# Last unit of the last layer in two halves of 196 columns, with a bank of sums for each half

**Profile.** How to read it: one execution, slowest core, us unless ns; L and a number is a source line. 1 busy time by engine, 2 the same in 40 slices (tenths; PEclk the granted TensorE clock), 3 DMA queues, 4 the chain that set the end, 5 groups by cost and what they waited for, 6 DMA issues and landing times.

```text
span 141.1 us, 3652 instructions; the slowest of 8 cores (140.3 to 141.1 us)
## 1 busy us (share of the span) xinstructions
PE 125.8 (89%) x1544; PEld 71.1 (50%) x1544; DVE 86.0 (61%) x209; ACT 71.6 (51%) x145; POOL 31.1 (22%) x48
## 2 busy tenths in 40 slices
PE   5996698998888889999998969999898979999980
PEld 3643476666334344445445947433377656444540
DVE  6289933084920066685975371693896963699962
ACT  4547860065364669784874444452211841875500
POOL 8728700000000000000000890100193004660000
PEclk9999999999999999999999999999999999999999
DMA  4899950000000000000000000000000000254001
GB/s 120 191 245 323 294 209 5 0 5 2 2 0 5 0 0 0 0 0 0 5 0 0 5 0 5 0 0 5 0 0 0 2 5 5 64 150 132 5 0 57
DMA packets 4367, 6.48 MB, mean 46 GB/s; under 512 B 944, under 2 KB 3104, under 8 KB 4352
## 3 DMA queue, kind: packets, MB, share of 16 engines
q1 hardware_dynamic: 3888, 5.64, 14.2%
q0 software_dynamic: 288, 0.60, 1.5%
q10 hardware_dynamic: 176, 0.02, 0.1%
HBM read 4.85 MB, written 0.20 MB: 36 GB/s over the span
## 4 chain that ended last, share of the span: by engine, by line
PE 74%; DVE 13%; ACT 6%; issue 3%; DMA 2%; DVEq 0%; ACTq 0%
PE psum L708 24%; PE psum L931 7%; PE psum L526 4%; PE psum L889 3%; PE psum L834 3%; PE psum L538 2%; PE psum L787 2%; PE psum L920 2%; PE psum L646 2%; PE psum L1027 2%; PE psum L939 2%; PE psum L532 2%; PE psum L976 2%; PE psum L813 2%; DMA qk_weights<-qk 2%
## 5 line engine op out<-in xcount | busy, mean ns | idle before, releaser
L708 PE MATMUL psum<-keys_and_wv_then_pairs,w_w 128*64 128x392 f32 (+4 forms) x144 | 25.5, 506 | 1.3 <-DVE keys_and_wv_then_pairs L1216 1.1
L475 POOL TENSOR_SCALAR map_c<-keys_and_wv_then_pairs,vectors 32x392 f32<-32x392 f32 (+1 forms) x8 | 6.9, 864 | 61.2 <-DVE keys_and_wv_then_pairs L1253 60.6
L708 PEld LDWEIGHTS psum<-keys_and_wv_then_pairs,w_w 128*64 128x64 f32 x144 | 11.6, 135 | 14.4 <-issue 11.4
L538 PE MATMUL psum<-idle_zeros 128*128 128x256 bf16 x86 | 13.8, 297 | 1.1 <-DVE table_warmer L1081 1.1
L931 PE MATMUL psum<-reached,act_tables 128*32 128x392 f16 (+2 forms) x288 | 12.4, 306 | 0.8 <-ACT argument L1646 0.8
L708 PE MATMUL psum<-keys_and_wv_then_pairs,w_dw 128*64 128x336 f32 (+2 forms) x48 | 8.6, 506 | 2.2 <-DVE keys_and_wv_then_pairs L1187 1.1
L538 PEld LDWEIGHTS psum<-idle_zeros 128*128 128x128 bf16 x86 | 7.9, 105 | 5.2 <-issue 2.8
L1239 DVE TENSOR_SCALAR keys_and_wv_then_pairs<-psum,vectors 64x392 f32<-64x392 f32 (+5 forms) x15 | 8.2, 547 | 2.3 <-PE psum L708 2.2
L931 PEld LDWEIGHTS psum<-reached,act_tables 128*32 128x32 f16 x288 | 6.3, 96 | 5.8 <-DVE reached L1385 1.6
L1572 ACT ACTIVATE keys_and_wv_then_pairs<-psum,vectors 64x392 f32<-64x392 f32 (+5 forms) x15 | 7.8, 517 | 2.9 <-PE psum L708 2.7
L1586 ACT ACTIVATE keys_and_wv_then_pairs<-psum 64x392 f32<-64x392 f32 (+5 forms) x15 | 6.5, 434 | 4.5 <-PE psum L708 4.2
(11 more groups left out here) (208 smaller groups left out, 236.7 us busy)
## 6 DMA issues: line engine op xcount, KB each, us to landing
w_l<-pack_l SPq DMA_DIRECT2D x1, 704.0 KB, 10.5
weighted<-argument SPq DMA_DIRECT2D x6, 98.0 KB, 2.7
weighted<-argument POOLq DMA_DIRECT2D x6, 98.0 KB, 3.0
w_dw<-pack_dw SPq DMA_DIRECT2D x2, 256.0 KB, 8.3
w_gate<-pack_gate SPq DMA_DIRECT2D x1, 464.0 KB, 7.6
x_windows<-xw SPq DMA_DIRECT2D x2, 196.0 KB, 3.0
x_parity<-xp SPq DMA_DIRECT2D x1, 392.0 KB, 5.3
near_products<-xq SPq DMA_DIRECT2D x1, 392.0 KB, 6.6
```

What stands on the lines that cost most here:

```text
L475: nc.gpsimd.tensor_scalar(inner(PC, r0, nr)[at:at + 32], src[:, first:first + nr, 1 + q:1 + q + SIDE - 1:2], V[lanes, VCOL["vb"]:VCOL["vb" ...
L538: nc.tensor.matmul(psum[:, bk, 0:IDLE], zeros[:, 0:128], zeros[:, :], start=True, stop=True)
L708: mm = nc.tensor.matmul(psum[MAIN[h], bk, 0:n * SIDE], w[:, x, h, :], maps[h][:, span(h, first, n, entries), x:x + SIDE], start=(x == 0 an ...
```

**Old kernel.**

| what | value |
|---|---|
| time, median of 3 runs | 142.96 us (142.76 to 143.12) |
| time of the profiled execution | 143.03 us |
| span of its slowest core (core 2) | 141.1 us |
| spans of all cores | 140.3 to 141.1 us |
| mean granted TensorE clock, by core | 0.993 to 1.000 |
| TensorE matmul busy | 125.8 us (89%) |
| VectorE busy | 86.0 us (61%) |
| ScalarE busy | 71.6 us (51%) |
| GpSimd busy | 31.1 us (22%) |
| chain that ended last | PE 74%, DVE 13%, ACT 6%, issue 3%, DMA 2% |

**Reference program.**

```python
def wsilu(x):
    xh = x.astype(jnp.float16)
    idx = jnp.clip(jnp.searchsorted(_BK, xh, side='left') - 1, 0, _A.shape[0] - 1)
    quad = _A[idx] * xh * xh + _B[idx] * xh + _C[idx]
    y = jnp.where(xh < _BK[0], 0.0, jnp.where(xh >= _BK[-1], xh, quad))
    return y.astype(x.dtype)

h = wsilu(conv1x1(x, dc0_w, dc0_b))
h = conv1x1(depthwise3x3(h, dc2_w, dc2_b), dc3_w, dc3_b)
out = h + x
f = wsilu(conv1x1(out, ffn0_w, ffn0_b))        # 128 channels: four units of 32
f1, f2 = jnp.split(f, 2, axis=1)
f = conv1x1(f1 + f2, ffn2_w, ffn2_b)
return (f + out + x) * quant_step
```

**Patch.** Sums B and C of unit 5 are each kept in two banks, one for columns 0 to 195 and one for 196 to 391, and every matmul on them becomes two of 196 columns, the second straight behind the first (sum A stays whole). t1, t3 and the two closing sums are then made half by half, with a wait for each half. ScalarE seeds C in two halves, the second after unit 4's t3, whose bank it takes over. The second half of unit 4's projection is moved from ahead of unit 5's sum of t3 to behind it.

```diff
@@ -128,10 +128,18 @@
 A_BANK, B_BANKS, C_BANKS = 0, [5, 6], [7, 1]
 SET_ORDER = [0, 1, 3, 2]
 OUT_CHUNKS = [(0, CROWS // 2), (CROWS // 2, CROWS // 2)]
+LAST_B_BANKS, LAST_C_BANKS = [6, 3], [1, 5]
 
 
 def unit_width(u):
     return HALF * D_CHUNKS[u][1] if u < FIRST_F else CW
+
+
+def unit_parts(u, banks, last_banks):
+
+    if u < UNITS - 1:
+        return [(banks[u % len(banks)], slice(0, unit_width(u)))]
+    return [(last_banks[k], slice(HALF * r0, HALF * (r0 + nr))) for k, (r0, nr) in enumerate(OUT_CHUNKS)]
 
 
 def starts(u):
@@ -924,21 +932,32 @@
                 g = F_ORDER[u - FIRST_F]
                 return W["f0"][:, 128 * g:128 * (g + 1)]
 
-            def table(u, coef, bk, s):
-
-                n = unit_width(u)
+            def table(u, coef, parts, s):
+
                 for j in range(4):
-                    mm = nc.tensor.matmul(psum[32 * j:32 * j + 32, bk, 0:n], tab[:, coef, s, :],
-                                          masks[:, u % 2, s, j, 0:n], start=(coef < 2 and s == SET_ORDER[0]),
-                                          stop=(coef == 0 and s == SET_ORDER[-1]), skip_group_check=True)
+                    for bk, c in parts:
+                        mm = nc.tensor.matmul(psum[32 * j:32 * j + 32, bk, c], tab[:, coef, s, :],
+                                              masks[:, u % 2, s, j, c], start=(coef < 2 and s == SET_ORDER[0]),
+                                              stop=(coef == 0 and s == SET_ORDER[-1]), skip_group_check=True)
                 return mm
 
-            def add16(src, bk, u):
-                n = unit_width(u)
+            def add16(src, bk, u, c):
                 for j in range(4):
-                    mm = nc.tensor.matmul(psum[32 * j:32 * j + 32, bk, 0:n], ident16[:, 32 * j:32 * j + 32],
-                                          src[:, u % 2, 0:n], start=False, stop=True, skip_group_check=True)
+                    mm = nc.tensor.matmul(psum[32 * j:32 * j + 32, bk, c], ident16[:, 32 * j:32 * j + 32],
+                                          src[:, u % 2, c], start=False, stop=True, skip_group_check=True)
                 return mm
+
+            def a_parts(u):
+
+                return [(A_BANK, slice(0, unit_width(u)))]
+
+            def b_parts(u):
+
+                return unit_parts(u, B_BANKS, LAST_B_BANKS)
+
+            def c_parts(u):
+
+                return unit_parts(u, C_BANKS, LAST_C_BANKS)
 
             def slopes(u, sets):
 
@@ -947,30 +966,33 @@
                         pe.wait_ge(S["mask_set"], DVE_SETS * u + s + 1)
                     else:
                         pe.wait_ge(S["sign_set"], u + 1)
-                    mm = table(u, 0, A_BANK, s)
+                    mm = table(u, 0, a_parts(u), s)
                     if s == SET_ORDER[-1]:
                         mm.then_inc(S["a_mm"], 1)
-                    table(u, 1, B_BANKS[u % 2], s)
+                    table(u, 1, b_parts(u), s)
 
             def close_b(u):
-                pe.wait_ge(S["t1_ready"], u + 1)
-                add16(t1, B_BANKS[u % 2], u).then_inc(S["b_mm"], 1)
+                for k, (bk, c) in enumerate(b_parts(u)):
+                    pe.wait_ge(S["t1_ready"], u + 1 + k)
+                    add16(t1, bk, u, c).then_inc(S["b_mm"], 1)
 
             def close_c(u):
-                pe.wait_ge(S["t3_ready"], u + 1)
-                add16(t3, C_BANKS[u % 2], u).then_inc(S["c_mm"], 1)
+                for k, (bk, c) in enumerate(c_parts(u)):
+                    pe.wait_ge(S["t3_ready"], u + 1 + k)
+                    add16(t3, bk, u, c).then_inc(S["c_mm"], 1)
 
             def constants(u):
 
-                pe.wait_ge(S["seeded"], u + 1)
+                pe.wait_ge(S["seeded"], u + 1 + (1 if u == UNITS - 1 else 0))
                 for s in SET_ORDER:
-                    table(u, 2, C_BANKS[u % 2], s)
-
-            def project(u):
+                    table(u, 2, c_parts(u), s)
+
+            def project(u, halves=(0, 1)):
 
                 n = u - FIRST_F
                 g = F_ORDER[n]
-                for k, (r0, nr) in enumerate(OUT_CHUNKS):
+                for k in halves:
+                    r0, nr = OUT_CHUNKS[k]
                     pe.wait_ge(S["f_ready"], u + 1 + (k if u == UNITS - 1 else 0))
                     for j in range(4):
                         mm = nc.tensor.matmul(psum[32 * j:32 * j + 32, F2_BANKS[k], 0:nr * HALF],
@@ -1001,12 +1023,12 @@
                     pe.wait_ge(S["mask_set"], s + 1)
                 else:
                     pe.wait_ge(S["sign_set"], 1)
-                mm = table(0, 0, A_BANK, s)
+                mm = table(0, 0, a_parts(0), s)
             mm.then_inc(S["a_mm"], 1)
             constants(0)
             pe.wait_ge(S["rep_dve"], 4)
             for s in SET_ORDER:
-                table(0, 1, B_BANKS[0], s)
+                table(0, 1, b_parts(0), s)
             close_b(0)
             pe.wait_ge(S["xh_ready"], 2)
             slopes(1, SET_ORDER[:2])
@@ -1071,8 +1093,9 @@
                 slopes(u, SET_ORDER[2:])
                 constants(u)
                 close_b(u)
-                project(u - 1)
+                project(u - 1, (0,) if u == UNITS - 1 else (0, 1))
             close_c(UNITS - 1)
+            project(UNITS - 2, (1,))
             project(UNITS - 1)
 
         @block.vector
@@ -1386,32 +1409,33 @@
                                             ALU.is_ge).then_inc(S["mask_set"], 1)
 
             def times_a(u):
-                n = unit_width(u)
                 if u != FIRST_F:
                     dve.wait_ge(S["xh_ready"], u + 1 if u < FIRST_F else u)
                 dve.wait_ge(S["a_mm"], u + 1)
-                nc.vector.scalar_tensor_tensor(t1[:, u % 2, 0:n], psum[:, A_BANK, 0:n], first_a, xh[:, u, 0:n],
-                                               ALU.add, ALU.mult).then_inc(S["t1_ready"], 1)
+                for _, c in unit_parts(u, B_BANKS, LAST_B_BANKS):
+                    nc.vector.scalar_tensor_tensor(t1[:, u % 2, c], psum[:, A_BANK, c], first_a, xh[:, u, c],
+                                                   ALU.add, ALU.mult).then_inc(S["t1_ready"], 1)
 
             def times_b(u):
-                n = unit_width(u)
-                dve.wait_ge(S["b_mm"], u + 1)
-                nc.vector.scalar_tensor_tensor(t3[:, u % 2, 0:n], psum[:, B_BANKS[u % 2], 0:n], first_b, xh[:, u, 0:n],
-                                               ALU.add, ALU.mult).then_inc(S["t3_ready"], 1)
+                for k, (bk, c) in enumerate(unit_parts(u, B_BANKS, LAST_B_BANKS)):
+                    dve.wait_ge(S["b_mm"], u + 1 + k)
+                    nc.vector.scalar_tensor_tensor(t3[:, u % 2, c], psum[:, bk, c], first_b, xh[:, u, c],
+                                                   ALU.add, ALU.mult).then_inc(S["t3_ready"], 1)
 
             def finish(u):
-                dve.wait_ge(S["c_mm"], u + 1)
+                if u < UNITS - 1:
+                    dve.wait_ge(S["c_mm"], u + 1)
                 if u < FIRST_F:
                     r0, nr = D_CHUNKS[u]
                     nc.vector.scalar_tensor_tensor(inner(PA, r0, nr), rows(xh[:, u, 0:nr * HALF]), BREAKS[0],
                                                    rows(psum[:, C_BANKS[u], 0:nr * HALF]), ALU.is_ge, ALU.mult
                                                    ).then_inc(S["f_ready"], 1)
                     return
-                for r0, nr in OUT_CHUNKS if u == UNITS - 1 else [(0, CROWS)]:
-                    c = cols(r0, nr)
+                for k, (bk, c) in enumerate(unit_parts(u, C_BANKS, LAST_C_BANKS)):
+                    if u == UNITS - 1:
+                        dve.wait_ge(S["c_mm"], u + 1 + k)
                     nc.vector.scalar_tensor_tensor(fout[:, u - FIRST_F, c], xh[:, u, c], BREAKS[0],
-                                                   psum[:, C_BANKS[u % 2], c], ALU.is_ge, ALU.mult
-                                                   ).then_inc(S["f_ready"], 1)
+                                                   psum[:, bk, c], ALU.is_ge, ALU.mult).then_inc(S["f_ready"], 1)
 
             copy_in(0, "d0b4")
             make_masks(0, [0, 1, 2])
@@ -1635,10 +1659,13 @@
 
             def seed_constant(u):
 
-                n = unit_width(u)
                 if u >= 2:
                     act.wait_ge(S["f_ready"], u - 1)
-                nc.scalar.copy(psum[:, C_BANKS[u % 2], 0:n], vcol("c0").to_broadcast([128, n])).then_inc(S["seeded"], 1)
+                for k, (bk, c) in enumerate(unit_parts(u, C_BANKS, LAST_C_BANKS)):
+                    if k == 1:
+                        act.wait_ge(S["t3_ready"], u)
+                    nc.scalar.copy(psum[:, bk, c], vcol("c0").to_broadcast([128, c.stop - c.start])
+                                   ).then_inc(S["seeded"], 1)
 
             def argument_out(u, at, args):
                 act.wait_ge(S["h_mm"], args)
```

**After the run.** About level: a run takes 0.42% less time than it did.

The changed kernel took 142.40 us (median of 20 runs, 142.04 to 142.94) against 142.99 us of the kernel before (median of 20 runs, 142.63 to 143.53). The ratio is 0.9958, with a 95% interval of 0.9947 to 0.9968: faster by 0.59 us in the medians, and by 0.46 to 0.76 us over the interval.

A forecast was written before the change was run, and what follows sets the result against it. The prediction took a chain of VectorE and TensorE, taking turns from t1 to the projection, to set the end. With the projection 0.55 us earlier and the stores unchanged, 142.96 - 0.55 = 142.4 us, range 142.1 to 143.3.

The forecast's parts named there:

- The mechanism: Unit 5's chain from t1 to the projection: halves let VectorE and TensorE overlap, projection at 136.41 instead of 136.97.
- The moved half of the projection: Unit 4's second half projection, some 0.33 us, fits in TensorE's gap before unit 5's projection.
- The tables' halved matmuls: The sums' own matmuls on TensorE, halved to 196 columns, should cost nothing extra.
- The time at which TensorE comes free: Ahead of unit 5's first closing sum: TensorE free near 134.95, so that sum starts there instead of 135.13.
- The rival of neighbours on the same columns: 64 halved matmuls run one behind the other, 41 ns each instead of 20: end 0.8 us later, 143.8 us; slower given 0.18.
- the term behind it: Unit 5's projection starts 0.55 us earlier; y_out halves and stores follow unchanged, so the whole gain reaches the end.

**Why the prediction was right, and where one step was wrong.**

**The mechanism: right, and it is the cause of the gain.** Forecast was that the last unit's chain (t1, its sum into B, t3, its sum into C, `ffn_act`), in which VectorE and TensorE took turns, would overlap on two halves. With both halves and their banks VectorE's y_out, behind the projection, starts 2.71 us after t1 instead of 3.14 us, 0.43 us earlier on every core. With sums B and C each kept in one bank for both halves, so that VectorE waited for both halves of a sum before it read one, y_out started at 3.11 us, and the kernel took 143.11 us against 143.01 us: the halving alone brought 0.03 us. So 0.40 of the 0.43 us come from VectorE working on one half while TensorE sums the other, for which this kernel used a second bank.

The Trainium skill, page "PSUM — Partial Sum Buffer", section "PSUM bank collisions raise a hardware error", says that two engines may not touch one bank in the same 32 partitions at the same time, even at different columns. No run here shows that; overlap within one bank was for that reason not tried.

**The moved half of the projection: right, though its size was misread.** The second half of unit 4's projection was said to fit into TensorE's idle time behind the sum of t3. With the halves kept and the projection put back whole ahead of that sum, the sum of t3 started 0.15 us later and y_out stood at 2.85 us; with the move alone, without halves, y_out stood at 3.15 us, as before within 0.01 us, and the time was 143.03 against 143.01 us. So the move is worth 0.14 us with the halves, a part of the 0.40 us above, and nothing without: whole, the sum waited for VectorE anyhow. The 0.33 us named for the half is not half of a row of the projection (0.84 or 0.87 us, so about 0.43 us) but 8 float32 matmuls at 41 ns, the rate of 48 of them in 2.20 us. It fitted all the same: the weights that follow the moved half still waited 0.25 us for `ffn_act`.

**The tables' halved matmuls: right within 0.03 us.** The halved matmuls that sum the coefficient tables over the masks were said to cost nothing extra. TensorE's last run ahead of the closing sum, 8 whole and 48 halved matmuls, held it for 1.40 us; 32 whole ones, in the kernel with one bank for each sum, held it for 1.37 us.

**The time at which TensorE comes free: wrong by 0.10 us.** The step said that TensorE would come free 0.44 us after the start of t1 (near 134.95), that is 1.28 us after its run of 32 matmuls began at 133.67 and 0.07 us after the last four of them start, at 134.88. But the matmuls start in fours 0.17 us apart, and the next start is a whole 0.17 us behind the last four. So 32 whole matmuls hold TensorE 1.37 us, on every core of the kernel with one bank for each sum, where the first closing sum starts 0.53 or 0.54 us after t1. In the kernel before this was hidden, as t1 was ready only after that (the closing sum started at 135.13); with halves it is what the first closing sum waits for (its weights are loaded at 135.24, its matmuls start at 135.33). Together with the 0.03 us above it makes the 0.13 us by which the first closing sum came late, 0.57 us after t1 instead of 0.44. All later steps kept their forecast distances within 0.02 us, so the tail (from t1 to y_out) gained 0.43 us instead of 0.55 us.

**The rival of neighbours on the same columns: rightly held back.** By this rival the two halves of a matmul, neighbours on the same 32 columns of the array, would run one behind the other, and the kernel would become slower, 143.8 us. The four parities of one half put ahead of the four of the other, so that neighbours use different columns, left every start where it was (1.41 against 1.40 us, y_out at 2.71 us).

**The time itself.** Forecast 142.4 us, measured 142.40 us, but the term behind it, 0.55 us (0.56 us by the forecast's own two times of the projection, 136.97 and 136.41), was 0.12 us too large, so that the agreement is in part luck. The medians differ by 0.59 us, the tail by 0.43 us, and the 95% interval of the ratio corresponds to 0.46 to 0.76 us. What brought the rest, 0.03 us at least, stays open. It isn't in the stage ahead, where 3.18 us pass from unit 4's t1 to unit 5's in both kernels. Averaged over the eight cores of every run, where the time takes the slowest core alone, a core's span was 140.55 us in the kernel before (31 runs), 140.04 us in the changed kernel (20 runs) and, over 10 runs each, 140.27 us with the projection put back, 140.54 us with one bank for each sum and 140.59 us with the move alone: some 0.5, 0.3, 0 and 0 us shorter, which follows the tails, shorter by 0.43, 0.29, 0.03 and 0 us. The kernel with the other order of the same matmuls, whose tail is the same 2.71 us, measured 142.77 against 143.01 us (0.9981, interval 0.9957 to 1.0004; mean span 140.22 us), so differences of this size between two kernels of equal tail occur. From y_out to the end of the span passed between 3.00 and 3.73 us over all cores and kernels profiled, whatever was changed: that stretch holds y_out and the stores, and it scatters more than the rest that is to be explained.

**What to carry to other kernels.**

Where two engines take turns on a chain with nothing left to hide it, cut the chain's data in two and give each half its own bank: here that was worth 0.43 us of 3.14 us, the move below included, against 0.03 us where the halves shared a bank and VectorE waited for both. Then look at what stands ahead of each half in the other engine's order, and move what nobody waits for behind it; such a move is worth something only once the overlap has made that engine the one waited for (0.14 us here, nothing before). And read from the starts, not from busy time, when an engine comes free.

**What the runs showed of the hardware that was not expected.**

Matmuls of 128 x 32 start in fours: 0.17 us apart with 392 columns, 0.08 to 0.09 us apart with 196, both in float16. Two that follow each other on the same 32 columns of the array run at the same rate as two on different ones (1.40 and 1.41 us for the run of 56); this goes by the order in the two kernels, as the rows don't show which columns a matmul used.

Halving a VectorE operation that reads PSUM costs little when the halves follow each other: of the chain's second step, t3, a half took 356 ns (the mean of 361 and 351) against 567 ns for the whole, and yet the two took 0.63 us together, as the second starts some 0.28 us behind the first. The Trainium skill, page "VectorE: DVE Perf Modes", section "The TRN2 errata — SBUF-src ops pay a fixed extra latency per instruction", gives, without a faster mode, 120 cycles plus one per element at 0.96 GHz for VectorE from PSUM to SBUF, by which a half would take 329 ns and a whole 533 ns, as estimates. The trace's 356 and 567 ns are 27 and 34 ns longer, with nearly the same difference between them (211 against 204 ns).
